# Rearranged slots, a third bank for the last shifted scores, and 24 slots instead of 27 between a score and its shifted score, in a two-branch attention layer

## The diff under test

- `SHIFT_LAG` is 24 instead of 27. The shifted score, the values, the clips and the jobs counted from the values (head transposes, output projections, the feed-forward) come 3 slots earlier against the scores.
- The "max" job stands at slot 16n + 19 instead of 16n + 18, so 5 slots before the first shifted score of its quad instead of 9. GpSimd's split keeps slot 16n + 17.
- The `wake` matmuls of slots 0 to 27 are gone; those before slot 0 stay.
- For the second batch element, the transpose of x moves from slot 1 to 0, `q_rope` and `q_swap` from 7 and 9 to 8 and 10, `v0` and `v1` from 12 and 15 to 22 and 25, and the steps that hang on them with them.
- The last 24 units, whose shifted scores come after the last score, rotate over three banks: the two of `shift_ps` and the last bank of `score_ps`.

```diff
--- before.py
+++ after.py
@@ -62,13 +62,12 @@
 
 
 
-SHIFT_LAG = 27
+SHIFT_LAG = 24
 
 VALUE_LAG = 5
 
 
 WAKE_FIRST, WAKE_THEN = 8, 2
-WAKE_SLOTS = 0, 28
 FIRST_SLOTS = 2
 Q_TERM_PARTS = (HI, HI, HI, MID, MID, LO)
 K_TERM_PARTS = (HI, MID, LO, HI, MID, HI)
@@ -101,17 +100,18 @@
     return value_slot(QUADS * p + 2 * gh + 1, NT - 1) + 1
 
 
+LATE_SHIFT = ALL_UNITS - SHIFT_LAG
 LAST_SLOT = heads_slot(PHASES - 1, 1) + 12
 
 
 def pe_jobs():
 
     jobs = [(-20, "merge", 0), (-19, "xT", 0), (-18, "k_rope", 0), (-17, "k_swap", 0), (-16, "q_rope", 0),
-            (-15, "q_swap", 0), (-14, "v0", 0), (-13, "v1", 0), (1, "xT", 1), (3, "k_rope", 1), (5, "k_swap", 1),
-            (7, "q_rope", 1), (9, "q_swap", 1), (12, "v0", 1), (15, "v1", 1)]
+            (-15, "q_swap", 0), (-14, "v0", 0), (-13, "v1", 0), (0, "xT", 1), (3, "k_rope", 1), (5, "k_swap", 1),
+            (8, "q_rope", 1), (10, "q_swap", 1), (22, "v0", 1), (25, "v1", 1)]
     for b in range(B):
         jobs += [(PLAIN_AT[b][0], "k_plain", b), (PLAIN_AT[b][1], "q_plain", b)]
-    jobs += [(QUNITS * n + 18, "max", n) for n in range(PHASES * QUADS)]
+    jobs += [(QUNITS * n + 19, "max", n) for n in range(PHASES * QUADS)]
     for k in range(OUTPUTS):
         p, half = min(k, PHASES - 1), k // PHASES
         jobs += [(heads_slot(p, gh) + OT_AFTER[p][gh] + half, f"oT{gh}", k) for gh in range(2)]
@@ -402,6 +402,15 @@
         def tiles(ap):
             return ap.rearrange("p (t c) -> p t c", t=NT)
 
+        def shift_ring(u):
+
+            late = u - LATE_SHIFT
+            if late < 0:
+                return shift_ps[:, u % SHIFT_BANKS, :], SHIFT_BANKS
+            if late % 3 == 0:
+                return score_ps[:, SCORE_BANKS - 1, :], 3
+            return shift_ps[:, (LATE_SHIFT + late % 3 + 1) % SHIFT_BANKS, :], 3
+
         def scored_of(unit):
 
 
@@ -547,9 +556,10 @@
                 if u % QUNITS == 0:
                     pe.wait_ge(max_landed, 2 * 16 * (u // QUNITS + 1))
 
-                need(pe, weighed, u - SHIFT_BANKS + 1)
+                to, ring = shift_ring(u)
+                need(pe, weighed, u - ring + 1)
                 row = HALF * (i % 2)
-                pe.matmul(shift_ps[:, u % SHIFT_BANKS, :],
+                pe.matmul(to,
                           kt[p % 2][row:row + ROWS, i // 2, 128 * tile:128 * tile + 128],
                           qt[p % 2][row:row + ROWS, i // 2, :], start=True, stop=True).then_inc(shifted, 1)
 
@@ -681,10 +691,10 @@
                 pe.matmul((shift_ps if of < ALL_UNITS else score_ps)[:, half, :], kt[0][row:row + ROWS, 0, 0:128],
                           kt[0][row:row + ROWS, 0, :], start=True, stop=True)
 
-            def wake(times, of=kt[0][:, 0, :]):
+            def wake(times):
 
                 for _ in range(times):
-                    pe.matmul(o_ps[:, :], of[:, 0:128], of, start=True, stop=True)
+                    pe.matmul(o_ps[:, :], kt[0][:, 0, 0:128], kt[0][:, 0, :], start=True, stop=True)
 
 
             pe.wait_ge(rows_blank, 1)
@@ -702,8 +712,6 @@
                     partner(slot + 1)
                 if 0 <= slot - SHIFT_LAG < ALL_UNITS:
                     shift(slot - SHIFT_LAG)
-                if WAKE_SLOTS[0] <= slot < WAKE_SLOTS[1] and not at_slot(JOBS, slot):
-                    wake(1, places_bf[0][:, 0:S])
                 for quad, tile in at_slot(values, slot):
                     value(quad, tile)
                 for name, k in at_slot(second, slot):
@@ -726,7 +734,7 @@
 
                     need(act, valued, NT * (quad - 2) + tile + 1)
                 act.wait_ge(shifted, u + 1)
-                act.activation(weights[:, QUAD * (quad % 2) + j, tile, :], shift_ps[:, u % SHIFT_BANKS, :], ACT.Exp,
+                act.activation(weights[:, QUAD * (quad % 2) + j, tile, :], shift_ring(u)[0], ACT.Exp,
                                scale=SCALE).then_inc(weighed, 1)
 
             def copy_max(n):
```

## The program it belongs to

```python
def reference(x, ...):                          # x: (16, 512, 128) float32
    xn = layernorm(x)
    return x + plain(xn) + rope_branch(xn)

def plain(xn):                                  # 16 heads of 8, scale 1/sqrt(8)
    q, k, v = split(xn @ Wqkv.T)
    s = einsum('bhqd,bhkd->bhqk', q, k) * scale
    e = exp(clip(s - max(s, -1), -50, 50))
    return ((e / (sum(e, -1) + 1e-6)) @ v) @ Wout.T

def rope_branch(src):
    q, k, v = src @ Wq, src @ Wk_c @ Wk, src @ Wv_c @ Wv      # 16 heads of 8
    a = softmax(rope(q) @ rope(k).T / sqrt(8)) @ v
    x = rmsnorm(src + a @ Wo, norm1_w)
    shared = swiglu(x @ W_shared_in) @ W_shared_out
    w = top-2 gates over 8 experts in 2 groups
    routed = sum_e (swiglu(x @ W1_shared) @ W2_experts[e]) * w[:, e]
    return rmsnorm(x + shared + routed, norm2_w)
```

## Where the time went without the edit

| | us |
|---|---|
| median of 3 runs (lowest, highest) | 322.27 (320.25, 347.49) |
| the profiled execution's own time | 321.53 |
| its span on the slowest core (all cores) | 319.7 (315.6 to 319.7) |
| PE busy | 283.3 (89%) |
| DVE busy | 241.9 (76%) |
| ACT busy | 200.7 (63%) |
| POOL busy | 127.2 (40%) |
| chain that ended last: PE, POOL, ACT, issue, DVE | 59%, 14%, 10%, 8%, 7% |
| mean granted TensorE clock of that core (all cores) | 0.957 (0.957 to 0.984) |

### Profiler output for the unedited kernel

The page is one execution under the profiler, slowest core; times in us unless marked ns, Lnnn a source line. Parts: engine busy times, 40 slices in busy tenths (PEclk is TensorE's granted clock), DMA queues, the critical chain, the costliest instruction groups (busy, mean ns, idle before and its releaser), DMA issues.

```text
span 319.7 us, 4623 instructions; the slowest of 8 cores (315.6 to 319.7 us)
## 1 busy us (share of the span) xinstructions
PE 283.3 (89%) x1468; PEld 85.2 (27%) x1468; DVE 241.9 (76%) x389; ACT 200.7 (63%) x425; POOL 127.2 (40%) x247
## 2 busy tenths in 40 slices
PE   5888979898899898999999999997886999998884
PEld 2332312121222232232242322231123132221212
DVE  2567859678798779767858998888997688884652
ACT  1062234678778768876756778774763567776861
POOL 4998620021100115222452445585656132448410
PEclk9599978799999999999999999998999799997999
DMA  6047407164370440700030400000000000000000
GB/s 173 19 116 124 107 8 190 45 158 136 115 189 26 85 105 2 190 12 0 4 77 22 107 1 3 2 2 1 0 4 0 1 5 1 2 2 34 0 2 33
DMA packets 12720, 16.81 MB, mean 53 GB/s; under 512 B 2156, under 2 KB 9004, under 8 KB 12556
## 3 DMA queue, kind: packets, MB, share of 16 engines
q1 hardware_dynamic: 12696, 16.52, 20.8%
HBM read 9.40 MB, written 6.82 MB: 51 GB/s over the span
## 4 chain that ended last, share of the span: by engine, by line
PE 59%; POOL 14%; ACT 10%; issue 8%; DVE 7%; DMA 1%; POOLq 0%; ACTq 0%; DVEq 0%
PE o_ps L570 16%; PE score_ps L541 13%; PE shift_ps L552 7%; ACT weights L729 6%; PE side_ps L657 5%; PE side_ps L664 5%; PE side_ps L645 4%; DVE negmax L882 3%; PE side_ps L603 3%; PE side_ps L584 2%; POOL hidden L1176 2%; PE o_ps L687 2%; POOL xn L1119 1%; PE side_ps L631 1%; PE score_ps L681 1%
## 5 line engine op out<-in xcount | busy, mean ns | idle before, releaser
L882 DVE TENSOR_REDUCE negmax<-score_ps 128x1 f32<-128x512 f32 x256 | 165.5, 684 | 47.0 <-PE score_ps L541 46.3
L729 ACT ACTIVATE weights<-shift_ps 128x512 f32<-128x512 f32 x256 | 144.5, 597 | 73.6 <-PE shift_ps L552 71.3
L552 PE MATMUL shift_ps<-qt,kt 64*128 64x512 bf16 x256 | 91.4, 393 | 9.7 <-ACT weights L729 9.3
L541 PE MATMUL score_ps<-kt,qt 64*128 64x512 bf16 x256 | 88.5, 394 | 4.3 <-DVE negmax L882 3.0
L570 PE MATMUL o_ps<-weights,vt 128*32 128x512 f32 x512 | 70.6, 624 | 2.4 <-DVE weights L941 1.2
L941 DVE TENSOR_SCALAR weights<-weights 128x2048 f32<-128x2048 f32 x31 | 43.7, 1410 | 7.9 <-ACT weights L729 7.9
L541 PEld LDWEIGHTS score_ps<-kt,qt 64*128 64x128 bf16 x256 | 19.9, 94 | 96.9 <-DVE negmax L882 65.4
L1134 POOL CAST max_parts<-negmax 128x16 bf16<-128x16 f32 x16 | 4.0, 247 | 81.2 <-DVE negmax L882 81.1
L1188 POOL TENSOR_TENSOR roped<-roped 128x512 f32<-128x512 f32 (+2 forms) x24 | 22.9, 956 | 26.0 <-ACT roped L815 24.7
L552 PEld LDWEIGHTS shift_ps<-qt,kt 64*128 64x128 bf16 x256 | 19.9, 93 | 35.6 <-ACT weights L729 29.9
L815 ACT ACTIVATE roped<-side_ps,gate 128x128 f32<-128x128 f32 x64 | 18.3, 370 | 6.4 <-PE side_ps L664 6.4
(11 more groups left out here) (139 smaller groups left out, 276.3 us busy)
## 6 DMA issues: line engine op xcount, KB each, us to landing
kt<-k_dram SPq DMA_DIRECT2D x30, 96.0 KB, 3.5
qt<-q_dram SPq DMA_DIRECT2D x30, 96.0 KB, 4.0
w_ffn_sb<-in_w_ffn_dram SPq DMA_DIRECT2D x1, 1797.0 KB, 9.2
k_dram<-k_parts SPq DMA_DIRECT2D x8, 192.0 KB, 3.0
q_dram<-q_parts SPq DMA_DIRECT2D x8, 192.0 KB, 3.3
k_dram<-k_parts SPq DMA_DIRECT2D x8, 128.0 KB, 2.5
q_dram<-q_parts SPq DMA_DIRECT2D x8, 128.0 KB, 3.1
x_in<-in_x_dram SPq DMA_DIRECT2D x2, 256.0 KB, 5.0
```

The costliest lines, as they stand in the source:

```text
L541: pe.matmul(score_ps[:, u % SCORE_BANKS, :], qt[p % 2][row:row + ROWS, i // 2, 128 * tile:128 * tile + 128], kt[p % 2][row:row + ROWS, i / ...
L552: pe.matmul(shift_ps[:, u % SHIFT_BANKS, :], kt[p % 2][row:row + ROWS, i // 2, 128 * tile:128 * tile + 128], qt[p % 2][row:row + ROWS, i / ...
L729: act.activation(weights[:, QUAD * (quad % 2) + j, tile, :], shift_ps[:, u % SHIFT_BANKS, :], ACT.Exp, scale=SCALE).then_inc(weighed, 1)
L882: dve.tensor_reduce(negmax[:, n % 2, tile, i % 2, i // 2:i // 2 + 1], score_ps[:, u % SCORE_BANKS, :], AX.X, ALU.max, negate=True).then_in ...
```

## A guess before measuring

TensorE was taken to bound the middle, first maxima the lead-in, an engine exchange the tail. Gains of about 5 us, less 2 for stalls and 1 for clock, netted 2 to 3 off 322.3: 319.5 us, range 315.0 to 325.0.

## Measured

The kernel now needs 12.2% more time.

| | before | after |
|---|---|---|
| median us | 321.45 | 360.06 (359.79 to 361.31) |
| ratio, 95% interval | | 1.1217 (1.1176 to 1.1257) |
| span of the profiled execution, slowest core | 319.7 | 359.4 |
| mean granted TensorE clock by core | 0.957 to 0.984 | 0.904 to 0.945 |

The change made the kernel 12% slower, 38.6 us. A few executions, such as one of 347.49 us of the kernel before, ran in a slower state in which the cores of one die show a lower clock; they count in the medians (without them 320.64 instead of 321.45 us here, and further down 344.44 instead of 345.09 and 339.75 instead of 339.96), but not in the ratios. The page of the kernel after: busy time of each engine, then TensorE's busy tenths and granted clock in 40 slices of 9 us, then two groups of instructions.

The account below looks back on a forecast made before the run.

Parts of the forecast that it names:

- the middle of the kernel: The long stretch between lead-in and tail: TensorE bounds it, busy 94.5 of 100 us, at about 1.02 us a slot.
- no matmul that counts is removed, so the gain can only be at the two ends: Whole kernel: only lead-in and tail can get shorter; gains there sum to about 5 us.
- The waits: Middle: about five of the fifteen quads stall TensorE by 0.4 us for late maxima, a loss of 2 us.
- hand-over: Middle: max job to ScalarE copy's end 2.8 us plus two DMAs 1.7, 4.5 us, against five slots, 5.1 us.
- The clock: Lead-in into the dense middle: less matmul work may keep the clock low for longer, a loss of about 1 us.
- The lead-in: Start of kernel: first shifted score at about 47.8 us, 4.7 us sooner, with a net gain of 0.5 us.
- The tail: End of kernel, bound by the TensorE, ScalarE and values exchange: gains of 2.2 us from fewer slots, 2.4 from another bank.
- the third bank: Tail: takes about 0.4 us off ScalarE's 0.66 us wait per group of four units, six groups, 2.4 us gained.
- the three slots: Tail: shorter by three slots of about 0.74 us, 2.2 us gained.
- The way to the other side that was named: Middle and lead-in: 15 stalls of 0.6 us, half clock some 5 us longer, 328 us; slower by over 2% 0.08.

## Afterwards

### Why the prediction was wrong

The prediction was 319.5 us, 2 to 3 us faster; the kernel took 360.06 us, slower by 38.6. The main cause is the lag of 24 itself: with everything else of the change kept and the lag back at 27, the kernel took 319.79 us. It costs in two ways that the runs separated.

- **The same half of the rows: 13 to 15 us. Missed altogether.** The forecast took the middle of the kernel as it was, 1.02 us a slot. But the score and the shifted score of one slot are 64 rows high each, and the even lag put both on the same half of the array. They start 0.22 us apart instead of together. With only the halves made opposite again at lag 24, the time fell from 360.06 to 345.09 us; with only the halves made the same in the kernel before, at lag 27, it rose from 322.17 to 334.98 us (one execution). The step that failed is "no matmul that counts is removed, so the gain can only be at the two ends": no matmul was added either, but which ones run side by side had changed. The forecast read the rows of `score` and `shift` apart, never the two starts in one slot, although both stand in the timeline at the same time stamp.

- **The late maxima and the new neighbours of the jobs: about 25 us. The waits were foreseen, at a sixth of their size; the neighbours were not.** The forecast had five quads stall by 0.4 us, 2 us. With opposite halves, lag 24 took 345.09 us and lag 27 319.79. In the profile of lag 24 with opposite halves, 10 quads wait 1.3 us each for the DMA of the maxima, 13.0 us in all. The forecast set a hand-over of 4.5 us from max job to landing against five slots of 1.02 us, 5.1 us, and both terms failed. The hand-over took 5.0 to 6.6 us where TensorE waited for it: the 1.7 us put down for the two DMAs was the time of their issue, and the second landed 1.2 us behind the end of its own. This stood in the kernel before, where the second DMA landed 4.6 to 6.1 us behind the start of the max job in all quads but the first. And the five slots are four whole ones and a score: in the changed kernel TensorE came to the wait 3.4 to 5.6 us behind the start of the max job. Comparing the spans of the two kernels with opposite halves, lag 24 and lag 27, 342.4 and 317.1 us, TensorE was idle 19.8 us more and busy 5.5 us more, at a mean clock lower by 0.03. Beside the 13.0 us for the DMA, the max job waited 5.4 us for a side bank behind the head division, a wait that lag 27 does not have.

- **The clock: right in kind, much too small.** About 1 us was set for it, out of the lead-in. The dips came in the middle, behind the waits. On the slowest core the clock was 0.53 for the 17.2 us behind one pair of waits, and the same work took 43.4 us there and 36.4 on a core that had the same waits without the dip: 7.0 us. These two cores ended at 359.4 and 350.8 us, with mean clocks of 0.904 and 0.945. This cost is a part of the two above, not beside them. When the waits were filled with matmuls of no use, the clock rose from 0.92 to 0.96 and the time stayed at 358.35 us, so the filling took back what the clock and the shorter waits gave.

- **The lead-in: nearly right in size, with a miscount in it.** The first shifted score was forecast at 47.8 us and came at 47.6. But in the kernel before it came at 51.5 us, not at the 52.5 that was read: eight whole slots and 8.1 us lay between the max job and it, not nine and 9.1. So it came 3.9 us sooner, not 4.7. Up to the second max job, which stands a slot later now, the slowest cores differ by 0.8 us in favour of the change, where 0.5 had been forecast; by the mean of the eight cores (56.1 and 57.2 us) that gain is not there.

- **The tail: the third bank about right, the three slots wrong.** 4.6 us were expected, 2.4 for the third bank and 2.2 for three slots fewer. From the start of the last score to the end, the kernel before took 33.6 us. With the lag at 27 and the third bank it took 31.0 (30.98 and 33.64 us, so 2.7 less; 1.9 less by the mean of the eight cores). The changed kernel took 36.0. At lag 24 the `partner` matmuls of the tail share the half of the shifted scores too; with opposite halves it took 33.8. What makes this still 2.8 us longer than at lag 27 is not shown; the last max job ran 7.0 us behind the last score, against 3.7 before and with the lag at 27.

- **The way to the other side that was named pointed the right way, too weakly.** It had maxima late in nearly every quad and a low clock, 328 us. The waits were twice as long as its 0.6 us, the clock fell in the middle, and the second cause was missing.

What stays open: how the 25 us divide between the short hand-over and the places of the other jobs. With the max job moved three slots later at lag 27 the kernel took 339.96 us, but that gives it the same neighbours as lag 24. With lag 26 and opposite halves no matmul waited for the DMA, and it still took 340.63 us (one execution). There the max job shares a slot with head transposes, and in four quads it waited 7.9 us in all for GpSimd's split of the maxima, which had come behind GpSimd's work on the experts. So the places of the jobs alone can cost as much as the short hand-over, and the two are not additive in any way that these runs show. A lag of 25, odd, was not run: with the jobs where they are the engines' orders block each other, so other slots would have to move with it.

### What to carry to other kernels

Where small matmuls run side by side on parts of the array, the pairing is a property of the schedule: after any change of a lag, an order or a buffer count, check which parts of the array the neighbours in the instruction stream use, and look in the timeline at whether their starts coincide. Sum a hand-over through a DMA from the producer's start to the landing, not to the end of the issue's row, and compare it with the work that really stands between, counted instruction by instruction in its shortest stretch, not with a number of mean slots. When a schedule is moved against fixed slots, list for each job what now stands beside it in the shared banks; the lag alone moved the max job from ahead of the head transposes to behind them. And look at every core of the profile before pricing the clock: cores that ran the same program here differ by 8.6 us.

### What the runs showed of the hardware

- Four 64-row matmuls of 512 bf16 columns in the order half 0, half 0, half 1, half 1 took 0.54 us, as long as in the order of alternating halves: the third started within 0.01 us of the first, ahead of the second, which started 0.23 us later. By this the cost of the same half should be 0.22 us not in each slot but in each run of an odd count of slots with nothing between them: 71 such runs are 15.6 us, and 12.8 us were measured.
- A DMA of 6 KB from one SBUF tile into another took 1.88 to 1.94 us from the start of its issue to its landing, 0.75 us of it the issue. Two of them one behind the other took 2.75 us from the first issue at 57.98 us to the second landing at 60.73.
- After TensorE of core 0 had been busy 0.40 of 2.8 us, it ran 17.2 us at a mean granted clock of 0.53, 16.94 us of them busy; behind a wait of 0.97 us that ended at 227.6 us, the clock stayed 1.00 in the next four us. Every core of this execution had the first pair of waits (1.07 and 1.86 us), and what came of it differed: the lower level held for 13.7 to 20.5 us on four cores, for 6.8 on two and not at all on two.
